# A fused attention and expert kernel: expert steps in two waves, and the attention product ahead of the weight transposes

## The chip, the cores and the metric

One core of a Trainium2 chip runs the whole program: TensorE for matrix products, VectorE and ScalarE for work on tiles, GpSimd for powers and for DMAs with computed addresses, SyncE for the other DMAs, and 16 DMA engines that all queues share. The metric is device time in microseconds, median of the runs.

## What is computed

Four batches of 1024 tokens of width 256. First attention over channels (the 256 by 256 scores are a product over the sequence), then a block of 16 experts, of which each token takes four:

```python
x = x + _layernorm(_L0_attn_ref(_layernorm(x), Wq, Wk, Wv, Wo))
x = x + _layernorm(_L0_ffn_ref(_layernorm(x), norm_w, gate_w, gate_b, w1, b1, w2, b2))

def _L0_ffn_ref(x, ...):
    t = xf * jax.lax.rsqrt(jnp.mean(xf * xf, axis=-1, keepdims=True) + EPS) * norm_w
    vals, idx = jax.lax.top_k(t @ gate_w.T + gate_b, TOP_K)
    G = zeros(M, E) with softmax(vals) at idx
    h = jnp.einsum('mh,eoh->emo', t, w1) + b1[:, None, :]
    a = jnp.minimum(h[..., ::2], LIMIT)
    b = jnp.clip(h[..., 1::2], -LIMIT, LIMIT)
    act = a * jax.nn.sigmoid(ALPHA * a) * (b + 1.0)
    y = jnp.einsum('emi,edi->emd', act, w2) + b2[:, None, :]
    return x + jnp.einsum('me,emd->md', G, y)
```

## The kernel before

**Front.** `front(i, side)` handles one batch on every engine: batch 0, then a loop over batches 1 and 2, then batch 3. TensorE: `turn_weights` transposes a third of an expert's raw weights (12 per batch, n = 0 to 11, through banks 6 and 7), `attend` is the attention product, `gram_of` and `scores_of` start the attention of the next batch, `logits_of` gives the routing logits, `ranks_of` the place of each token within its expert. ScalarE takes the squares of the attention output and of the new x, and copies the high half of each turned weight; VectorE subtracts the low half (`low_weights`, which counts `w_low`), norms, adds, chooses experts. `turn_weights(i, n)` waits for `w_low` of n - 2. A raw weight buffer is loaded again by SyncE when `w_low` shows that it is free.

**Powers.** The two norms of a front go over GpSimd: VectorE writes the variance (`var_eps`), GpSimd raises it to -1/2 (`power`, line 490), VectorE goes on with the result: `attention_added` adds the attention output to x (line 1143), `u_of` writes u (line 1159), the input of the routing.

**Rows.** Eight row tiles per batch (j = 0 to 7) are staged by ScalarE (high half) and VectorE (`stage_rows`, lines 1220 to 1222), and GpSimd scatters each in four DMAs to `expert_rows` in HBM, one region per expert (`scatter`, line 507). Rows 0 and 1 go at the end of the batch's own front, rows 2 to 7 in the next one. GpSimd's order in a front is: scatter row 2 of the batch before, power, scatter row 3, power, scatter rows 4 to 6, power for the next norm, scatter row 7, scatter rows 0 and 1 of this batch.

**Between.** After the last batch: counts per expert, a table of steps (which expert, which row), biases per step; SyncE writes a pad of 256 empty rows behind each of 17 regions (line 384) at places that depend on the counts, and loads b2 (line 388). It then waits for all scatters.

**Experts.** 79 steps of 256 rows. SyncE per step (`load_tile`): reads the row and the expert from the table, waits until step s - 4 is done with its buffer, loads the tile transposed (line 405), waits until the result of step s - 8 is sent, loads its marks (line 409), every fourth step a bias block. TensorE: `first` (line 996), then `second` of step s - 2 (line 1009). GpSimd adds the results to HBM in two indirect DMAs a step (`send`, line 553) with a bounds check, since tiles may hold empty rows. Four result buffers. The end sums the results, adds the b2 part and takes the last norm.

Of the kernel before, what the change touches and what calls it, by code (L numbers as in the profile page):

```python
# [53 lines left out]
def moe_block(nc, x, wq, wk, wv, wo, norm_w, gate_w, gate_b, w1, b1, w2, b2, out):  # L54
# [13 lines left out]

    FIRST, SECOND = 0, 2
# [18 lines left out]
    with ExitStack() as ctx:  # L88
# [26 lines left out]
        zero_rows = sb("zero_rows", [P, ROW])  # L115
        step_at = sb("step_at", [1, SPAN], I32)
        step_row = sb("step_row", [1, SPAN], I32)
        step_mark = sb("step_mark", [1, SPAN], I32)
        pad_row = sb("pad_row", [1, E + 1], I32)
# [31 lines left out]
        square_out = sb("square_out", [P, 2, D], BF16)  # L151
# [3 lines left out]
        tile_i = sb("tile_i", [E, 1], I32)  # L155
        tiles = sb("tiles", [E, 1], BF16)
        tiles_less = sb("tiles_less", [E, 1], BF16)
        tiles_to = sb("tiles_to", [E, 2])
        step_no = sb("step_no", [E, SPAN])
        pad_f = sb("pad_f", [1, E + 1])  # L160
        pad_base = sb("pad_base", [1, E + 1])
# [13 lines left out]
        passed, here, step_f = (xnT[0:n, m * SPAN:(m + 1) * SPAN] for m, n in enumerate((E, E, 1)))  # L175
        passed = passed.bitcast(BF16)[:, 0:SPAN]
        xnT, gram, prod, mixer = (v.rearrange("p (c d) -> p c d", c=C) for v in (xnT, gram, prod, mixer))
        probs = gram
        uT = uT.rearrange("p (r n) -> p r n", r=2)
# [30 lines left out]
        bias_raw, bias_rows = (raw1[0:E, 1].rearrange("p c n -> p (c n)")[:, i * O:(i + 1) * O] for i in range(2))  # L210
# [10 lines left out]
        pads_written = sem("pads_written")  # L221
        tile_loaded = [sem(f"tile_loaded{i}") for i in range(DATA)]
# [52 lines left out]
        passed_ready = sem("passed_ready")  # L275
        unit_biases_ready = sem("unit_biases_ready")
        steps_done = sem("steps_done")
        step_biases_done = sem("step_biases_done")
        step_biases_ready = sem("step_biases_ready")
# [30 lines left out]
        counts_row, counts_col, tiles_ahead = bank[5][0:1, 0:E], bank[5][0:E, E:E + 1], bank[5][0:E, E + 1:E + 2]  # L310
        step_expert, step_skip = bank[5][0:1, P:P + SPAN], bank[5][0:1, 2 * P:2 * P + SPAN]
# [24 lines left out]
        def _(sp):  # L336
# [32 lines left out]
            sp.wait_ge(zeros_ready, 1)  # L369
            for of in sums:  # L370
                sp.dma_start(of.rearrange("(p n) d -> p n d", p=P),
                             zero_rows[:, 0:D].unsqueeze(1).to_broadcast([P, N // P, D])).then_inc(sums_zeroed, 16)
            with sp.Fori(1, E // 2) as k:
                for r in range(2):
                    load_expert(k * 2 + r, r)


            sp.wait_ge(w_low, 3 * E)
            sp.dma_start(bias_raw, b1).then_inc(b1_loaded, 16)

            sp.wait_ge(pad_ready, 1)
            with sp.Fori(0, E + 1) as e:
                at = sp.value_load(pad_row[0:1, bass.ds(e, 1)], min_val=0, max_val=ROW_MAX)
                sp.dma_start(rows[bass.ds(at, T), :].rearrange("(p n) d -> p n d", n=2),
                             zero_rows[:].unsqueeze(1).to_broadcast([P, 2, ROW])).then_inc(pads_written, 16)
# [4 lines left out]
            sp.wait_ge(tables_ready, 1)  # L390
            sp.wait_ge(step_biases_ready, 1)
            sp.wait_ge(pads_written, 16 * (E + 1))
            for j in range(TB):
                sp.wait_ge(rows_sent[j], 16 * TOP * B)
# [21 lines left out]

            for c in range(RING):
                load_tile(0, c)
            with sp.Fori(1, ROUNDS - 1) as m:
                for c in range(RING):  # L420
                    load_tile(m, c)
# [40 lines left out]
        def _(pool):  # L462
# [16 lines left out]
            pool.memset(of_no_token[:, :, 1], 0.0).then_inc(consts, 1)  # L479
            pool.iota(of_no_token[:, :, 0].bitcast(I32), pattern=[[0, E]], base=N,  # L480
                      channel_multiplier=0).then_inc(consts, 1)
            pool.iota(step_no[:], pattern=[[1, SPAN]], base=0, channel_multiplier=0,
# [997 lines left out]
```

## Time and profile before

| | |
|---|---|
| three runs | 665.02, 667.31, 674.26 us; median 667.31 |
| the profiled execution | 667.96 us, its span in the trace 666.2 us |
| TensorE products | 529.1 us busy, 79% |
| VectorE | 480.2 us, 72% |
| GpSimd | 449.2 us, 67% |
| ScalarE | 313.4 us, 47% |
| DMA | 101.20 MB, mean 152 GB/s |
| mean granted clock of TensorE | 0.885 |

Times in the trace count from the start of the span. A row of a timeline gives start, duration, engine, line and operation; a bracket at its end is the idle time of the engine ahead of it and what ended that. A wait for several semaphores is put down to the one that came last.

### The profile page before, as it was taken

The page shows a single profiled execution, that of the slowest core. Times are in us where ns is not written, and L with a number is a line of the kernel's source. Part 1 is how long each engine was busy: PE and PEld are TensorE (multiplying, and loading weights), DVE is VectorE, ACT ScalarE, POOL GpSimd, SP SyncE. Part 2 cuts the span into 40 slices and gives each one's busy share as a digit, 9 for nine tenths or more (in the row PEclk, how much of TensorE's full clock was granted, in tenths as well). Part 3 has the DMA queues.
Part 4 walks back from the last instruction along what each step waited for, and adds up shares of the span by engine and source line. Part 5 has one row for each costly group of instructions (what it writes and reads, how often), then busy time and mean ns, then how long its engine had stood idle before and what let it go on. Part 6 is the DMA issues. An engine that isn't in the chain of part 4 may idle for free.

```text
span 666.2 us, 15525 instructions
## 1 busy us (share of the span) xinstructions
PE 529.1 (79%) x3923; PEld 454.7 (68%) x3924; DVE 480.2 (72%) x1286; ACT 313.4 (47%) x665; POOL 449.2 (67%) x364
## 2 busy tenths in 40 slices
PE   0889789689774540099999999999999999983973
PEld 0777667567663520088888888888888888872752
DVE  5236847947835660179989999999999999983675
ACT  1146346436345240035555555555555555554662
POOL 2001268768677677828878888888888878885773
PEclk9999779969766555589999999999999999996997
DMA  6991163453463357549998899998999899903783
GB/s 223 316 370 56 53 196 136 142 197 128 145 193 124 123 196 289 162 87 127 129 120 130 119 136 138 127 128 130 124 134 128 122 131 127 129 4 94 262 260 141
DMA packets 167524, 101.20 MB, mean 152 GB/s; under 512 B 118944, under 2 KB 153136, under 8 KB 167488
## 3 DMA queue, kind: packets, MB, share of 16 engines
q1 hardware_dynamic: 138592, 65.06, 41.1%
q0 software_dynamic: 28896, 35.70, 28.0%
q8 instruction: 17, 0.28, 0.2%
q14 instruction: 19, 0.16, 0.1%
HBM read 26.57 MB, written 57.18 MB: 126 GB/s over the span
## 4 chain that ended last, share of the span: by engine, by line
PE 55%; DVE 10%; SPq 9%; DMA 8%; issue 7%; POOL 7%; ACT 3%; DVEq 0%; ACTq 0%; POOLq 0%
PE bank L996 25%; PE bank L1009 13%; PE bank L874 5%; POOL expert_rows L507 5%; DMA W<-result_sums 4%; SPq L405 3%; PE bank L831 3%; PE bank L840 2%; PE bank L895 2%; DVE W L1234 2%; DMA raw<-in_L_ffn_w 2%; PE bank L934 2%; SPq L409 1%; SPq L401 1%; SPq L400 1%
## 5 line engine op out<-in xcount | busy, mean ns | idle before, releaser
L553 POOL DMA_INDIRECT result_sums<-area,marks x158 | 258.7, 1637 | 65.1 <-issue 29.2
L996 PE MATMUL bank<-area,W 128*128 128x256 f16 x1896 | 221.9, 274 | 37.2 <-DMA area<-expert_rows 37.2
L996 PEld LDWEIGHTS bank<-area,W 128*128 x1896 | 186.1, 98 | 60.9 <-issue 38.1
L507 POOL DMA_INDIRECT expert_rows<-stage,row_i x128 | 126.2, 986 | 59.1 <-issue 35.2
L1365 DVE TENSOR_SCALAR area<-bank,bias_ring 128x256 f32<-128x256 f32 x316 | 137.8, 477 | 18.5 <-PE bank L996 9.6
L1009 PE MATMUL bank<-W,area 128*128 x948 | 116.4, 273 | 1.3 <-ACT area L745 1.3
L1009 PEld LDWEIGHTS bank<-W,area 128*128 128x128 f16 x948 | 92.6, 98 | 12.6 <-issue 1.9
L745 ACT ACTIVATE area<-bank,marks 128x256 f32<-128x256 f32 x158 | 74.2, 473 | 43.3 <-PE bank L1009 41.3
L596 ACT ACTIVATE area<-area 128x512 f16<-128x512 f32 x79 | 49.8, 630 | 72.1 <-DVE area L1385 70.5
L735 ACT ACTIVATE area<-area 128x512 f32<-128x512 f32 x79 | 49.8, 630 | 61.9 <-DVE area L1365 61.2
L490 POOL TENSOR_TENSOR rstd_both<-var_eps,pow_half 128x8 f32<-128x8 f32 (+1 forms) x21 | 31.1, 1483 | 70.1 <-DVE var_eps L1105 60.3
L934 PE MATMUL bank<-ident,raw 128*128 128x128 f32 x192 | 40.2, 369 | 28.2 <-DVE W L1234 18.0
L1385 DVE SCALAR_TENSOR_TENSOR area<-area 128x512 f32<-128x512 f32 x79 | 54.7, 692 | 8.2
L1381 DVE SCALAR_TENSOR_TENSOR area<-area 128x512 f32<-128x512 f32 x79 | 54.7, 692 | 2.7
L934 PEld LDWEIGHTS bank<-ident,raw 128*128 128x128 f32 x192 | 30.9, 191 | 35.5 <-DVE W L1234 18.5
L1373 DVE TENSOR_TENSOR area<-area 128x512 f16<-128x512 f32 x79 | 53.9, 682 | 0.7 <-ACT area L596 0.7
L596 ACT ACTIVATE area<-bank 128x512 f32<-128x512 f32 x48 | 27.1, 597 | 51.7 <-PE bank L831 20.3
L650 ACT ACTIVATE W<-bank,norm_scaled 128x512 f16<-128x512 f32 x32 | 21.6, 688 | 31.6 <-PE bank L934 31.6
L576 POOL TENSOR_TENSOR W<-W 128x256 f32<-128x256 f32 x32 | 23.4, 756 | 15.4 <-DMA W<-result_sums 15.3
L874 PE MATMUL bank<-area 128*128 128x256 f32 x128 | 33.2, 425 | 0.0
L840 PE MATMUL bank<-area 128*128 128x256 f32 x128 | 30.4, 398 | 3.5 <-DVE area L1124 3.5
L874 PEld LDWEIGHTS bank<-area 128*128 128x128 f32 x128 | 27.7, 220 | 4.6
(157 smaller groups left out, 588.8 us busy)
## 6 DMA issues: line engine op xcount, KB each, us to landing
raw<-in_L_ffn_w SPq DMA_DIRECT2D x32, 256.0 KB, 3.4
result_sums<-zero_rows SPq DMA_DIRECT2D x2, 4096.0 KB, 21.2
W<-result_sums SPq DMA_DIRECT2D x32, 256.0 KB, 4.7
expert_rows<-zero_rows SPq DMA_DIRECT2D x17, 288.0 KB, 2.6
X<-in_L_attn_x SPq DMA_DIRECT2D x8, 512.0 KB, 5.2
raw<-in_L_ffn_w SPq DMA_DIRECT2D x32, 128.0 KB, 3.6
out<-W SPq DMA_DIRECT2D x8, 512.0 KB, 3.8
result_sums<-area,marks POOLq DMA_INDIRECT x158
```

What stands on the lines that cost most here:

```text
L507: pool.indirect_dma_start(rows, bass.IndirectOffsetOnAxis(ap=row_i[:, side, j * TOP + k:j * TOP + k + 1], axis=0), stage[:, j, :], None).t ...
L553: pool.indirect_dma_start(sums[c % 2], bass.IndirectOffsetOnAxis(ap=marks[:, c, h, 0:1].bitcast(U32), axis=0), y_t[:, c % RESULTS, h, :], ...
L596: return act.activation(to, of, ACT.Copy)
L745: act.activation(y_t[:, c % RESULTS, h, :], bank[4 + h][:, 0:D], ACT.Copy, scale=marks[:, c % RING, h, 1:2]).then_inc(y_ready, 1)
L874: last = pe.matmul(halves(j // 2)[j % 2], xnT[:, c, j * P:(j + 1) * P], mixer[:, c, :], start=(c == 0), stop=(c == C - 1))
L934: last = pe.transpose(to[:, c * D + q * P:c * D + (q + 1) * P], of, ident[:, :])
L996: last = pe.matmul(to, of, uT2[:, c % DATA, 2 * u_part + h, :], start=(n == 1), stop=(n == 3 * C))
L1009: last = pe.matmul(to, act_hl[:, c % 2, C * a_part + h, t * P:(t + 1) * P], W[:, bass.ds(at + (2 * W1PART + w_part * W2PART + h * D), D)], ...
L1365: last = dve.tensor_scalar(to[:, r, i * T:(i + 1) * T], h[:, i * T:(i + 1) * T], bias_ring[:, slot, C * k + i:C * k + i + 1], most * H_SCA ...
L1373: dve.tensor_tensor(act_hl[:, c % 2, C:2 * C].rearrange("p k t -> p (k t)"), b_t[:, c % 2, :], act_hl[:, c % 2, 0:C].rearrange("p k t -> p ...
L1381: dve.scalar_tensor_tensor(out=b_t[:, r, :], in0=b_t[:, r, :], scalar=(1.0 - LIMIT) * H_SCALE, in1=a_t[:, r, :], op0=ALU.max, op1=ALU.mult ...
L1385: dve.scalar_tensor_tensor(out=b_t[:, r, :], in0=b_t[:, r, :], scalar=A_SCALE / H_SCALE ** 2, in1=sig_t[:, r, :], op0=ALU.mult, op1=ALU.mu ...
```

## The change

The expert steps are split in two waves. Wave 0 is 32 steps that contain only full tiles of batches 0 to 2 (12288 choices fill at least 32 tiles of 256). Wave 1 is the other 47, with what wave 0 left and batch 3. Each wave has its own tables; those of wave 0 are made inside the front of batch 3, those of wave 1 between the first expert steps on TensorE and VectorE. SyncE loads b1 early, pads the last region early, starts the tiles when batches 0 to 2 have landed, loads b2 behind tile 7, and writes one of the 16 other pads behind each of tiles 8 to 23. GpSimd scatters row tiles 0 to 3 of batch 3, then after the sends of each of steps 0 to 15 one of the 16 DMAs that are left; the sends of wave 0 have no bounds check. `ffn_scales` goes behind rounds 4 to 7, the b2 split into the last round. In every front the attention product goes ahead of turns 0 and 1, with the squares, the staging of rows 2 to 4 and the drains of weights 0 to 3 moved behind the requests for power.

```diff
 (SyncE)
-            sp.wait_ge(w_low, 3 * E)
-            sp.dma_start(bias_raw, b1).then_inc(b1_loaded, 16)
-            sp.wait_ge(pad_ready, 1)
-            with sp.Fori(0, E + 1) as e:
...
-            for n in range(P // E):
-                sp.dma_start(b2_f[n * E:(n + 1) * E, :], b2).then_inc(b2_loaded, 16)
-            for j in range(TB):
-                sp.wait_ge(rows_sent[j], 16 * TOP * B)
+            sp.wait_ge(tables_ready, 1)
+            for j in range(TB):
+                sp.wait_ge(rows_sent[j], 16 * TOP * (B - 1))
             for c in range(RING):
                 load_tile(0, c)
+            sp.wait_ge(w_low, 3 * E)
+            for n in range(P // E):
+                sp.dma_start(b2_f[n * E:(n + 1) * E, :], b2).then_inc(b2_loaded, 16)
+            sp.wait_ge(pad_ready, 1)
+            with sp.Fori(1, 1 + E // RING) as m:
+                for c in range(RING):
+                    load_tile(m, c)
+                    pad((m - 1) * RING + c)
 (GpSimd)
+            for m in range(EARLY_ROUNDS):
+                for c in range(RING):
+                    send(m, c, full=True)
+                    if AHEAD + m * RING + c < TB * TOP:
+                        scatter_last(AHEAD + m * RING + c)
 (ScalarE, front)
-                high_weights(i, 0)
-                high_weights(i, 1)
-                staging(2)
                 for j in range(TB):
                     square(i, side, j)
+                staging(2)
+                high_weights(i, 0)
+                high_weights(i, 1)
 (TensorE, front)
+                attend(i)
+                if not next_batch:
+                    count_rows(0)
                 turn_weights(i, 0)
                 turn_weights(i, 1)
-                attend(i)
 (VectorE, front)
-                fill(2, (0, 1))
-                attention_added(i, 3 * i + 3, lambda: fill(3, (2, 3)))
-                u_of(i, side, 3 * i + 4, next_batch, lambda: fill(4))
+                attention_added(i, 3 * i + 3, lambda: fill(2, (0, 1)))
+                if not next_batch:
+                    tiles_of(0)
+                def fill_two():
+                    fill(3, (2, 3))
+                    fill(4)
+                u_of(i, side, 3 * i + 4, next_batch, fill_two)
 (VectorE, first round of the experts)
+                if c == 1:
+                    tiles_of(1)
+                elif c == 4:
+                    here_of(1)
+                elif c == 6:
+                    rows_of(1)
 (VectorE, last round)
                 step(ROUNDS - 1, c)
+                split_b2(c)
```

VectorE, start of a front in the loop, before. `stage` is the staging of a row of the batch before, `W` the drain of a turned weight, `var_eps` the request for a power, `X` the addition of the attention:

```order
L1124 TENSOR_SCALAR area<-X,mv,rstd_both 128x256 x8
L1220 TENSOR_TENSOR stage<-area,stage 128x256
L1221 COPY stage<-token 128x16
L1222 COPY stage<-dense 128x16
L1234 SCALAR_TENSOR_TENSOR W<-bank,norm_scaled,W 128x512 x2
L1105 TENSOR_SCALAR var_eps<-squares 128x8
L1220 TENSOR_TENSOR stage<-area,stage 128x256
```

The same place after:

```order
L1191 TENSOR_SCALAR area<-X,mv,rstd_both 128x256 x8
L1172 TENSOR_SCALAR var_eps<-squares 128x8
L1287 TENSOR_TENSOR stage<-area,stage 128x256
L1288 COPY stage<-token 128x16
L1289 COPY stage<-dense 128x16
L1301 SCALAR_TENSOR_TENSOR W<-bank,norm_scaled,W 128x512 x2
L1210 SCALAR_TENSOR_TENSOR X<-bank,rstd_both,X 128x256 x8
L1217 TENSOR_SCALAR var_eps<-squares 128x8
L1219 TENSOR_SCALAR ffn_rstd<-squares 128x8
L1287 TENSOR_TENSOR stage<-area,stage 128x256
```

Each staging of a row, which used to stand ahead of a request, now stands behind it.

TensorE at the same place, before (`L934` are weight turns, `L874` the attention product, `L840` the Gram product of the next batch):

```order
L934 MATMUL bank<-ident,raw 128x128 x8
L874 MATMUL bank<-area 128x256 x16
L934 MATMUL bank<-ident,raw 128x128 x8
L840 MATMUL bank<-area 128x256 x16
L851 MATMUL bank<-ident,area 128x128 x16
```

And after (`L976`, `L916` and `L882`):

```order
L916 MATMUL bank<-area 128x256 x16
L976 MATMUL bank<-ident,raw 128x128 x16
L882 MATMUL bank<-area 128x256 x16
L893 MATMUL bank<-ident,area 128x128 x16
L873 MATMUL bank<-wks,area 128x256 x4
```

The first two turns have gone from ahead of the product to behind it; four turns now stand between it and the Gram product.

SyncE between two tile loads of the loop before (`area` is the tile, `marks` its gates and tokens):

```order
L405 DMA_TRANSPOSE area<-expert_rows 128x4x256
L409 ISA
L409 DMA marks<-expert_rows 128x2x2
L400 ISA
L400 TENSOR_LOAD step_row
L400 ISA x2
L401 REGISTER_ALU
L401 TENSOR_LOAD step_mark
```

The same after, for tiles 8 to 23:

```order
L411 DMA marks<-expert_rows 128x2x2
L394 ISA
L394 TENSOR_LOAD pad_row
L394 ISA x2
L395 ISA
L395 DMA expert_rows<-zero_rows 256x1x288
L402 ISA
L402 TENSOR_LOAD step_row
L402 ISA x2
L403 REGISTER_ALU
L403 TENSOR_LOAD step_mark
```

A read of the pad's place and one DMA of 288 KB have come in between.

## Rows read from the trace of the kernel before

**Rows 1.** Timeline, VectorE, front of batch 3: start, duration, line, idle before
```profile
208.30 0.29 DVE L1150 TENSOR_SCALAR var_eps<-squares 128x8 f32<-128x8 f32 x1 [1.36 <-ACT square_out L664]
...
208.61 0.43 DVE L1220 TENSOR_TENSOR stage<-area,stage 128x256 f16<-128x256 f32 x1
...
210.60 2.70 DVE L1159 TENSOR_SCALAR area<-X,x_mean,rstd_both 128x256 f32<-128x256 f32 x8 [1.40 <-POOL rstd_both L490]
...
239.72 0.69 DVE L1234 SCALAR_TENSOR_TENSOR W<-bank,W 128x512 f16<-128x512 f32 x1 [0.98 <-ACT W L650]
```
**Rows 2.** Timeline, TensorE, first expert steps and step 14
```profile
282.44 10.33 PE L996 MATMUL bank<-area,W 128*128 128x256 f16 x72 [36.16 <-DMA area<-expert_rows]
...
338.49 2.81 PE L996 MATMUL bank<-area,W 128*128 128x256 f16 x24 [0.83 <-DMA area<-expert_rows]
```
**Rows 3.** The chain that ended last: start, duration, what (steps 23 and 24)
```profile
275.01 2.45 DMA expert_rows<-stage,row_i
...
374.16 2.62 PE bank L996 x24
...
378.09 2.62 PE bank L996 x24
```
**Rows 4.** Windows: busy PE, PEld, DVE, ACT, POOL; clock; DMA share; GB/s
```profile
250.00:260.00 10.00, 0.00 (x0) 0.00 (x0) 0.00 (x0) 0.00 (x0) 7.56 (x9) 0.50 0.81 295
450.00:500.00 50.00, 50.00 (x461) 44.81 (x459) 46.38 (x91) 28.28 (x52) 41.57 (x26) 1.00 0.94 129
```
**Rows 5.** Timeline, SyncE's queue, from the pads to tile 14
```profile
242.14 28.24 SPq L384 DMA_DIRECT2D expert_rows<-zero_rows  x17
270.59 4.06 SPq L388 DMA_DIRECT2D raw<-in_L_ffn_b  x8
278.84 1.36 SPq L405 DMA_TRANSPOSE area<-expert_rows  x1
...
307.22 1.25 SPq L405 DMA_TRANSPOSE area<-expert_rows  x1
...
332.06 1.25 SPq L405 DMA_TRANSPOSE area<-expert_rows  x1
```
**Rows 6.** Timeline, SyncE's queue, tiles 16 and 40
```profile
339.80 1.26 SPq L405 DMA_TRANSPOSE area<-expert_rows  x1
...
431.89 1.26 SPq L405 DMA_TRANSPOSE area<-expert_rows  x1
```
**Rows 7.** Timeline, TensorE, fronts of batch 0 (49.01) and batch 2
```profile
49.01 7.07 PE L840 MATMUL bank<-area 128*128 128x256 f32 x32
...
138.06 1.97 PE L934 MATMUL bank<-ident,raw 128*128 128x128 f32 x8 [2.73 <-DMA raw<-in_L_ffn_w]
139.82 9.04 PE L874 MATMUL bank<-area 128*128 128x256 f32 x32
```
**Rows 8.** Timeline, GpSimd, front of batch 2
```profile
142.50 0.96 POOL L507 DMA_INDIRECT expert_rows<-stage,row_i  x1 [0.82 <-DVE stage L1222]
...
156.80 1.89 POOL L490 TENSOR_TENSOR rstd_both<-var_eps,pow_half 128x8 f32<-128x8 f32 x1
```
**Rows 9.** Timeline, GpSimd, last scatter of batch 2
```profile
232.65 0.96 POOL L507 DMA_INDIRECT expert_rows<-stage,row_i  x1 [0.30 <-issue]
```
**Rows 10.** Timeline, VectorE, front of batch 2
```profile
156.42 0.29 DVE L1150 TENSOR_SCALAR var_eps<-squares 128x8 f32<-128x8 f32 x1 [1.36 <-ACT square_out L664]
...
159.09 2.86 DVE L1159 TENSOR_SCALAR area<-X,x_mean,rstd_both 128x256 f32<-128x256 f32 x8 [1.76 <-PE bank L851]
...
163.42 0.69 DVE L1129 TENSOR_REDUCE row_max<-bank 128x2 f32<-128x512 f32 x1 [0.97 <-PE bank L831]
...
170.16 0.29 DVE L1170 TENSOR_TENSOR logits<-bank,gate_b_all 128x128 f32<-128x128 f32 x1 [0.78 <-PE bank L895]
```
**Rows 11.** The page's head
```profile
span 666.2 us, 15525 instructions
```
**Rows 12.** One line's instructions: GpSimd's sends, ns min/median/max
```profile
L553 POOL DMA_INDIRECT result_sums<-area,marks x158: 1536/1543/2059, 296.4 to 606.5; - x158
```

More of the change, by code:

```diff
@@ L524, in front @@
                     scatter(i - 1, 1 - side, 7)
-                for j in range(2):
-                    scatter(i, side, j)
+                if next_batch:
+                    for j in range(2):
+                        scatter(i, side, j)
             power(1, 1)
@@ L534, in _, with scatter_last, send @@
             front(B - 1, (B - 1) % 2, next_batch=False)
-            for j in range(2, TB):
-                scatter(B - 1, (B - 1) % 2, j)
-            for b in range(B):
-                ffn_scales(b)
-            pool.wait_ge(step_biases_done, 1)
-            pool.memset(gate_quarters[:, :, 3, 1, :], 0.0).then_inc(gate_parts_zeroed, 1)
-            def send(m, c):
+            last_side = (B - 1) % 2
+            def scatter_last(n):
+                j, k = divmod(n, TOP)
+                if k == 0:
+                    pool.wait_ge(staged, TB * (B - 1) + j + 1)
+                    apart(pool)
+                scatter_choice(last_side, j, k, last_rows_sent)
+            def send(m, c, full=False):
                 if not live(m * RING + c):
@@ L679, in front @@
                 high_weights(i, 3)
-                for j in range(TB):
-                    square(i, side, TB + j)
                 staging(4)
@@ L1029, in _ @@
                 step(0, c)
-            with pe.Fori(1, ROUNDS - 1) as m:
+                if c == 1:
+                    count_rows(1)
+                elif c == 3:
+                    count_tiles(1)
+                elif c == 6:
+                    spread_steps(1)
+            with pe.Fori(1, EARLY_ROUNDS) as m:
+                for c in range(RING):
+                    step(m, c)
+            pe.wait_ge(tables_ready, 2)
+            with pe.Fori(EARLY_ROUNDS, ROUNDS - 1) as m:
                 for c in range(RING):
@@ L1256, in front @@
                 gates_of(i)
+                if not next_batch:
+                    rows_of(0)
                 places_of(i, side)
@@ L1348, in _ @@
-            for n, q in enumerate((P // 4, P // 2, P // 2)):
-                rest, part_rows = b2_f[q:q + P // 4, :], b2_parts[q:q + P // 4, :]
-                link(dve.tensor_tensor(rest, rest, part_rows, ALU.subtract))
-                if n < 2:
-                    link(dve.tensor_copy(part_rows, rest))
-                else:
-                    dve.tensor_copy(part_rows, rest).then_inc(b2_ready, 1)
+            for j in range(2, TB):
+                stage_rows(B - 1, (B - 1) % 2, j)
+            dve.wait_ge(staged, TB * B)
```

268 lines of the change are left out of this document (158 added, 110 removed).

## Prediction

> **What bounds the kernel now.** I read the busy tenths in slices first: the products fill nearly every slice except three in the middle. The order of time around them then shows three stages. In the front (to 240 us) four batches go through attention and routing. The last weight half is drained by VectorE from 239.72 on [rows 1]. Then TensorE stands still 36.16 us and waits for the first expert tile, 282.44 [rows 2]. The last stage of 79 expert steps is bound by TensorE: from one first product to the next it takes 378.09 - 374.16 = 3.93 us [rows 3], and TensorE is busy 50.00 of 50 us in it [rows 4].
>
> What fills the gap? Two queues. GpSimd issues the last batch's 32 scatters; the last one starts at 275.01 and lands 2.45 us later [rows 3]. SyncE pads 17 regions in 28.24 us and then loads b2 in 4.06 us [rows 5]. The tile load follows at 278.84. So the end is set by GpSimd's queue, and SyncE's is nearly as long.
>
> One thing more matters later. In the expert stage SyncE is not waiting for TensorE. Tile 16 is issued at 339.80 and tile 40 at 431.89 [rows 6]: 3.84 us per tile, against 3.93. And step 14 had to wait 0.83 us for its tile [rows 2], so its lead was nothing there. A free engine would run as far ahead as its buffers let it, so those 3.84 us are mostly what it takes to issue a tile.
>
> **The change, part by part.** The expert stage starts with 32 steps on rows of batches 0 to 2. 16 scatters and the 16 pads that depend on counts move into it, the b2 load too; ffn_scales and the b2 split as well. In the front the attention product goes ahead of weight turns 0 and 1.
>
> *Front, batch 0.* Nothing is scattered here. TensorE's Gram product of the next batch started at 49.01 [rows 7], right after turns 2 and 3. Now these turns wait until ScalarE and VectorE have drained turns 0 and 1, which come only behind the attention product: two turns and two drains of 0.69 us [rows 1] one after the other, about 2.9 us later. It carries through: +2.9.
>
> *Front, batches 1 and 2.* The product no longer waits for the raw weights and turns 0 and 1: it starts 2.73 + 139.82 - 138.06 = 4.5 us sooner [rows 7]. But look where the rows of the batch before are now staged. GpSimd's program is unchanged: scatter row 2, power, scatter row 3, power. Before, row 2 was staged early and its four scatters (from 142.50 on) lay under the attention product [rows 8]. Now VectorE stages it after it has asked for the power. So the power stands behind a copy of ScalarE and three short VectorE instructions (0.43 for the longest [rows 1], about 1.0 together), the wake of GpSimd (0.82 [rows 8]) and four scatters of 0.96 + 0.30 [rows 9] less the last gap: 1.0 + 0.8 + 4.8 = 6.6 us, less 0.3 for what VectorE did meanwhile. Net at this power: 6.3 - 4.5 = +1.8.
>
> The second power has the same trap and no gain to set against it. Before, VectorE asked at 156.42 and wrote u from 159.09, 2.67 us later [rows 10]. Now row 3 is staged after that request: 0.9 + 0.8 + 4.9 for staging, wake and scatters, and 1.9 for the power itself (1.89 [rows 8]) make 8.5 us, +5.8. VectorE had idled 0.97 and 0.78 us further down [rows 10]; that absorbs 1.7. So +4.1, and with the first +5.9 a batch, 11.8 for both.
>
> *Front, batch 3.* +1.8, and at the second power 8.5 instead of 210.60 - 208.30 = 2.3 [rows 1]: +6.2, with no idle time behind it to absorb it. All in all 2.9 + 11.8 + 1.8 + 6.2 = +22.7 us at u of the last batch. The last weight drain then ends near 240.4 + 22.7 + 1 (six short instructions for the first table) = 264.
>
> *Start of the experts.* The first tile needs the scatters of batch 2. Their last starts at 232.65 [rows 9], now at 255.4; it lands 2.45 later, and SyncE takes 1.4 us from there to the tile load (277.46 to 278.84 [rows 3, 5]): tile 0 is issued at 259.2 instead of 278.84. TensorE starts at 264, 18 us sooner than at 282.44.
>
> *Behind it, SyncE's queue.* Tiles 0 to 7 take what they took: tile 8 was issued 307.22 - 278.84 = 28.4 us after tile 0 [rows 5]. The b2 load is put in here: +4.1. Tile 8 is then issued at 291.7 and TensorE would want it at 264 + 31.5 = 295.6 (eight steps at 3.93), with a load of about 5 us between: the lead is gone. From there each of 16 tiles brings a pad: 28.24 / 17 = 1.66 us in its own loop [rows 5]; without that loop's jump I take 1.6. So SyncE takes 3.84 + 1.6 = 5.44 us per tile where TensorE needs 3.93, 87.0 us for 16. From issue to first product I take 5.0, the middle of 3.6 (tile 0) and 6.4 (tile 14, 332.06 to 338.49) [rows 2, 5].
>
> *Sum.* Step 24 starts at 259.2 + 28.4 + 4.1 + 87.0 + 5.0 = 383.7, against 378.09 before [rows 3]: +5.6 us. From there the pads are over and the pace is TensorE's again, in both kernels. The second wave's tables are small and ready 60 us ahead; cost 0. The b2 split was free in the gap; it is now seven short instructions in the last round, at most 7 x 0.43 = 3.0 us, at least nothing, since VectorE leaves about 0.3 us a step (46.38 busy of 50 [rows 4]). I take 0.5. ffn_scales lies in GpSimd's queue in wave 2, where it has time. Total +6.1: span 666.2 [rows 11] to 672.3, the profiled execution 667.96 to 674.1. That execution is 0.65 above the median of the three, 667.31; on the median it is **673**.
>
> Unseen costs. A full send has no bounds check; I bound it by 0.96 (a scatter [rows 9]) and 1.54 (a send [rows 12]), plus 0.30 each. Two of these and one scatter in steps 0 to 15 make 3.8 to 5.0 us a step; both lie under SyncE's 5.44, and the four result buffers hold the first eight steps. So either end costs 0. The small products for wave 2 in TensorE's first round lie under the same wait.
>
> **Rivals.**
> *The pads hide.* If SyncE's 3.84 was mostly waiting, tile and pad fit in 3.93 and step 24 starts 95.6 us after 264, at 360: -18, about 650. For it: the first eight tiles took only 3.5 us each. Against it: even 3.5 + 1.6 is above 3.93. It would need a tile of 2.3 us. With the DMA engines as the limit (below) it is nearer 655. Chance 0.13.
>
> *The powers do not wait.* If GpSimd's scatters were not in the way, batch 3's u would come some 25 us sooner than I say: about 645. The program order speaks against it. Chance 0.07.
>
> *TensorE's clock (slower).* In steps 8 to 23 TensorE idles 1.5 of 5.4 us. In the gap its granted clock was 0.50, in the full stage 1.00 [rows 4], which are 1.2 and 2.4 GHz. At the lower level a step takes 7.86 us. Above 5.44 this decides: 16 steps all at it cost 39 us (712), half of them 19 (692). Against it: a step at the low level leaves no idle time, so it should not last. Chance 0.12.
>
> *The DMA engines.* In the gap, ten us with six pads and eight scatters kept the 16 engines busy 0.81 of the time; the steady stage is at 0.94 already [rows 4]. 16 pads and some scatters are then 21 us of engines more, 1.3 a step on 3.7: 5.0 us, just under SyncE's 5.44. If they cost a third more in each other's company, steps take about 6.3, +15 us: 688. The Trainium skill, page DMA: Bandwidth & Descriptors, section Issuing engines are not separate DMA queues, says that transfers issued from any engine run on the same 16 engines and interleave. [...] Here it would set 5.0 us a step instead of 3.93 even if SyncE were free. The trace agrees as far as it goes: the share rises from 0.81 with one kind of traffic to 0.94 with the other. Chance 0.10.
>
> **How the numbers follow.** SyncE as the bound with a longer front 0.55, its own range 662 to 682 (pads 1.5 to 1.66 us, load 3.6 to 6.4, front +-5); the rivals 0.13, 0.07, 0.12, 0.10; 0.03 for something else. The measurement tells 2% from no change, 13 us: 654 and 681. Faster: most of the first two rivals, 0.16. Slower: clock, DMA and a rest of the first case, 0.24. Same: 0.60. The range 650 to 690 leaves out the second rival and the clock's worse half.
>
> **What would show it.** Right: the first product of the expert stage near 264; pads between tile loads, 5.4 us apart, and in steps 8 to 23 a wait of TensorE for the tile in each; GpSimd's power starting right behind four scatters in each front; u of batch 3 near 233. Wrong: no waits in steps 8 to 23 (first rival), a front that ends near 240 or before (second), a granted clock far below 1.00 between 300 and 385 us (third), pads that land much later than 2.6 us (fourth).

## The result and the profile after

The changed kernel takes **692.3 us** (median of 4, 688.92 to 696.97) against 667.16 for the one before in the same session: ratio 1.0381, 95% interval 1.033 to 1.0433. It is slower, 19 us more than the 673 forecast and 2.3 above the top of the range. Some executions are disturbed by several us: all ratios leave them out, and the traces of E11 and E12, which are of such executions, are not read. The page of the changed kernel, its span, the busy line, three of the rows of tenths and the chain by engine:

```profile
span 688.2 us, 15436 instructions
...
PE 545.4 (79%) x3939; PEld 459.2 (67%) x3940; DVE 482.9 (70%) x1301; ACT 308.3 (45%) x664; POOL 457.6 (66%) x366
...
PE   1878787876872568986877899999999998972974
...
POOL 2001165754773757788888688888888888786764
...
DMA  7991152362372437999999899977968687831784
...
PE 37%; SPq 16%; DVE 14%; issue 12%; POOL 10%; DMA 6%; ACT 4%; POOLq 0%; DVEq 0%; ACTq 0%
```

The same row of TensorE in the kernel before:

```profile
PE   0889789689774540099999999999999999983973
```

The two empty slices are gone. Instead there is a low place earlier, at the 2 (slice 13, from 206 us), and the first wave reads 8 9 8 6 8 7 7 8 where the full stage reads 9. The page ends 22.0 us later. POOL's row reads 8 nearly throughout the expert stage.

**The front.** VectorE and then GpSimd in the front of batch 3 (columns as in [rows 1]):

```profile
209.78 0.17 DVE L1172 TENSOR_SCALAR var_eps<-squares 128x8 f32<-128x8 f32 x1 [7.30 <-ACT area L710]
...
217.96 3.23 DVE L1210 SCALAR_TENSOR_TENSOR X<-bank,rstd_both,X 128x256 f32<-128x256 f32 x8 [5.89 <-POOL rstd_both L516]
...
222.55 0.17 DVE L1217 TENSOR_SCALAR var_eps<-squares 128x8 f32<-128x8 f32 x1 [0.95 <-ACT area L710]
...
230.83 2.70 DVE L1226 TENSOR_SCALAR area<-X,x_mean,rstd_both 128x256 f32<-128x256 f32 x8 [5.53 <-POOL rstd_both L516]
```

```profile
211.49 0.95 POOL L529 DMA_INDIRECT expert_rows<-stage,row_i  x1 [3.56 <-DVE stage L1289]
...
215.28 0.96 POOL L529 DMA_INDIRECT expert_rows<-stage,row_i  x1 [0.30 <-issue]
216.26 1.67 POOL L516 TENSOR_TENSOR rstd_both<-var_eps,pow_half 128x8 f32<-128x8 f32 x1
224.27 1.04 POOL L529 DMA_INDIRECT expert_rows<-stage,row_i  x1 [6.34 <-DVE stage L1289]
...
228.14 0.96 POOL L529 DMA_INDIRECT expert_rows<-stage,row_i  x1 [0.30 <-issue]
229.12 1.67 POOL L516 TENSOR_TENSOR rstd_both<-var_eps,pow_half 128x8 f32<-128x8 f32 x1
```

VectorE asks for the power at 209.78 and GpSimd starts it at 216.26, after the row's four scatters; the second time 222.55 and 229.12. VectorE stands still 5.89 and 5.53 us. In [rows 1] request and u were 2.3 us apart, here 8.3. The fronts of batches 1 and 2 show the same two waits. So u of batch 3 comes at 230.83 instead of 210.60.

**The first wave.** SyncE's queue, then TensorE (columns as in [rows 5] and [rows 2]):

```profile
258.11 1.35 SPq L407 DMA_TRANSPOSE area<-expert_rows  x1
...
285.78 3.71 SPq L427 DMA_DIRECT2D raw<-in_L_ffn_b  x8
...
291.18 1.27 SPq L407 DMA_TRANSPOSE area<-expert_rows  x1
...
320.45 1.27 SPq L407 DMA_TRANSPOSE area<-expert_rows  x1
321.99 2.19 SPq L411 DMA_DIRECT2D marks<-expert_rows  x1
325.37 0.59 SPq L395 DMA_DIRECT2D expert_rows<-zero_rows  x1
328.19 1.27 SPq L407 DMA_TRANSPOSE area<-expert_rows  x1
...
384.59 1.39 SPq L407 DMA_TRANSPOSE area<-expert_rows  x1
```

```profile
262.43 5.83 PE L1053 MATMUL bank<-area,W 128*128 128x256 f16 x29 [2.87 <-DMA area<-expert_rows]
...
383.56 2.79 PE L1053 MATMUL bank<-area,W 128*128 128x256 f16 x24 [1.36 <-DMA area<-expert_rows]
...
388.55 1.70 PE L1053 MATMUL bank<-area,W 128*128 128x256 f16 x14 [0.89 <-DMA area<-expert_rows]
...
541.83 2.78 PE L1053 MATMUL bank<-area,W 128*128 128x256 f16 x24
545.67 1.48 PE L1066 MATMUL bank<-W,area 128*128 x12 [1.06 <-ACT area L787]
...
607.74 2.78 PE L1053 MATMUL bank<-area,W 128*128 128x256 f16 x24
```

Tiles 8 to 24 are issued (384.59 - 291.18) / 16 = 5.84 us apart. From step 9 to step 24 TensorE is seen to wait for its tile at the start of every step but one (383.56 and 388.55 are two of these waits). Step 24 starts at 388.55, 10.5 us later than in [rows 3]. That stays about 10.5 until step 63 (541.83). Then a new wait comes in, for ScalarE at 545.67, which in turn waits for a free result buffer, and the last step's first product starts at 607.74; before it was 590.14, so +17.6.

The table of stretches for the wave and for the full stage (columns as in [rows 4]):

```profile
300.00:350.00 50.00, 35.79 (x293) 28.80 (x290) 31.27 (x60) 18.55 (x35) 41.73 (x28) 0.93 1.02 171
...
400.00:450.00 50.00, 50.00 (x460) 44.82 (x459) 46.28 (x90) 28.04 (x52) 41.85 (x27) 1.00 0.98 131
```

TensorE is busy 35.79 of 50 us among the pads at a granted clock of 0.93, and fully busy again from 400 on.

**The end.** Who is behind ScalarE's buffers? GpSimd, which sends them. First send, one ffn_scales and last send of the changed kernel, then first and last send of the kernel before:

```profile
278.11 1.62 POOL L588 DMA_INDIRECT result_sums<-area,marks  x1 [1.36 <-issue]
...
462.39 1.55 POOL L591 DMA_INDIRECT result_sums<-area,marks  x1 [0.30 <-issue]
463.40 2.71 POOL L523 TENSOR_TENSOR ffn_rstd<-ffn_rstd,pow_half 128x8 f32 x1
466.29 0.20 POOL L525 TENSOR_TENSOR ffn_bias<-x_mean_neg,ffn_rstd  x1 [0.17 <-POOL ffn_rstd L523]
467.58 1.64 POOL L591 DMA_INDIRECT result_sums<-area,marks  x1 [1.09 <-ACT area L787]
...
630.28 1.55 POOL L591 DMA_INDIRECT result_sums<-area,marks  x1 [0.30 <-issue]
```

```profile
296.41 1.68 POOL L553 DMA_INDIRECT result_sums<-area,marks  x1 [12.15 <-ACT area L745]
...
606.52 1.54 POOL L553 DMA_INDIRECT result_sums<-area,marks  x1 [0.30 <-issue]
```

The first send is 18.3 us sooner, but first to last now takes 352.2 us instead of 310.1. TensorE's 78 steps at 3.93 need 307. Before, GpSimd just kept up with that. Its sends in the page of the kernel before:

```profile
L553 POOL DMA_INDIRECT result_sums<-area,marks x158 | 258.7, 1637 | 65.1 <-issue 29.2
```

The mean send is 1.637 us, not the median 1.543 of [rows 12]. With 0.30 of gap behind each, 158 of them fill 306 of the 310.1 us: two sends take 3.87 us of a step's 3.93. Now 16 scatters lie between the sends (21.8 us with their gaps) and four ffn_scales: 462.39 to 467.58 is 5.19 us where two sends are 1.87 apart, so 3.3 more. The next two cost 3.3 as well and the last 2.7, 12.6 for the four. With 311 us of sends that is 345 us of work in a stretch of 352.2.

### The profile page after: what moved, and what is told of

It is laid out like the page before. It is cut to its first block, busy times and chain, and to the rows that moved or that the text cites. A ratio compares the mean times of both kernels' runs of the same rounds, so it can differ in the third digit from the quotient of the medians.

```text
span 688.2 us, 15436 instructions
## 1 busy us (share of the span) xinstructions
PE 545.4 (79%) x3939; PEld 459.2 (67%) x3940; DVE 482.9 (70%) x1301; ACT 308.3 (45%) x664; POOL 457.6 (66%) x366
## 4 chain that ended last, share of the span: by engine, by line
PE 37%; SPq 16%; DVE 14%; issue 12%; POOL 10%; DMA 6%; ACT 4%; POOLq 0%; DVEq 0%; ACTq 0%
PE bank L1053 14%; PE bank L1066 7%; PE bank L916 4%; SPq L407 4%; POOL result_sums L591 4%; POOL expert_rows L529 4%; SPq L403 2%; PE bank L882 2%; SPq L411 2%; PE bank L937 2%; PE bank L873 2%; SPq L402 2%; DVE area L1441 2%; DMA W<-result_sums 2%; ACT area L710 2%
## 5 line engine op out<-in xcount | busy, mean ns | idle before, releaser
L1053 PE MATMUL bank<-area,W 128*128 128x256 f16 x1896 | 225.7, 277 | 28.7 <-DMA area<-expert_rows 28.2
L529 POOL DMA_INDIRECT expert_rows<-stage,row_i x128 | 127.9, 999 | 83.5 <-DVE stage L1289 50.9
L591 POOL DMA_INDIRECT result_sums<-area,marks x94 | 156.2, 1662 | 32.3 <-issue 18.8
L588 POOL DMA_INDIRECT result_sums<-area,marks x64 | 107.4, 1679 | 26.5 <-issue 14.2
L787 ACT ACTIVATE area<-bank,marks 128x256 f32<-128x256 f32 x158 | 71.9, 471 | 60.4 <-PE bank L1066 34.1
L976 PE MATMUL bank<-ident,raw 128*128 128x128 f32 x192 | 39.2, 356 | 25.5 <-DVE W L1301 24.0
L976 PEld LDWEIGHTS bank<-ident,raw 128*128 128x128 f32 x192 | 29.0, 183 | 33.1 <-DVE W L1301 27.3
L882 PE MATMUL bank<-area 128*128 128x256 f32 x128 | 32.5, 418 | 3.5 <-DVE area L1191 3.5
L882 PEld LDWEIGHTS bank<-area 128*128 128x128 f32 x128 | 27.0, 214 | 7.9 <-issue 3.6
L916 PE MATMUL bank<-area 128*128 128x256 f32 x128 | 31.5, 409 | 0.7 <-ACT area L642 0.7
```

Of the source, the lines that this page charges most:

```text
L529: pool.indirect_dma_start(rows, bass.IndirectOffsetOnAxis(ap=row_i[:, side, j * TOP + k:j * TOP + k + 1], axis=0), stage[:, j, :], None).t ...
L588: pool.indirect_dma_start(sums[c % 2], to, of, None, compute_op=ALU.add).then_inc(result_sent[c], 16)
L591: pool.indirect_dma_start(sums[c % 2], to, of, None, bounds_check=last_token, oob_is_err=False, compute_op=ALU.add).then_inc(result_sent[c ...
L787: act.activation(y_t[:, c % RESULTS, h, :], bank[4 + h][:, 0:D], ACT.Copy, scale=marks[:, c % RING, h, 1:2]).then_inc(y_ready, 1)
L882: last = pe.matmul(halves(4)[h], turn_of(side, j)[:, h * P:(h + 1) * P], turn_of(side, j), start=(j == 0), stop=(j == TB - 1))
L916: last = pe.matmul(halves(j // 2)[j % 2], xnT[:, c, j * P:(j + 1) * P], mixer[:, c, :], start=(c == 0), stop=(c == C - 1))
```

## The experiments

Each ratio below is to the kernel before on the same chip. The experiments ran on two chips, so differences between the medians of two rows are good to a few us only. Times of events come from the one profiled execution.

| run | median us | ratio (95%) | tile 0 / tile 24 issued | first / last send |
|---|---|---|---|---|
| before | 667.31 | | 278.84 / 370.51 | 296.41 / 606.52 |
| after | 692.30 | 1.0381 (1.033-1.0433) | 258.11 / 384.59 | 278.11 / 630.28 |
| E1 ffn_scales moved | 683.57 | 1.0269 (1.0193-1.0344) | 257.75 / 383.47 | 277.64 / 621.36 |
| E2 old front order | 672.23 | 1.0105 (1.0058-1.0152) | 236.56 / 360.98 | 256.03 / 607.81 |
| E3 powers first | 667.44 | 1.0029 (0.9985-1.0073) | 235.38 / 360.71 | 254.32 / 607.91 |
| E4 before + new front | 682.83 | 1.0276 (1.0196-1.0356) | 296.73 / 387.12 | 313.36 / 620.74 |
| E5 pads on ScalarE | 685.42 | 1.031 (1.0249-1.0372) | 256.20 / 366.83 | 276.66 / 626.28 |
| E7 E3 + E1 | 654.66 | 0.9847 (0.9795-0.99) | 235.01 / 360.36 | 254.18 / 595.55 |
| E9 E7 + b2 load late | 655.14 | 0.9855 (0.9815-0.9895) | 234.30 / 356.03 | 253.68 / 594.36 |
| E8 E9 + pads on ScalarE | 657.82 | 0.9889 (0.985-0.9928) | 240.24 / 348.21 | 258.99 / 601.56 |
| E10 E7 + b2 split early | 657.60 | 0.9892 (0.9856-0.9929) | 240.29 / 364.17 | 259.38 / 600.51 |
| E13 E7 + old front order | 661.78 | 0.9954 (0.9919-0.999) | 238.14 / 363.45 | 257.17 / 601.41 |
| E14 E8, ffn_scales in the front | 655.13 | 0.9828 (0.9775-0.988) | 240.47 / 349.58 | 259.41 / 596.66 |
| E15 E3, ffn_scales in the front | 653.18 | 0.9837 (0.9799-0.9874) | 235.20 / 359.80 | 253.95 / 593.46 |

The profiled executions of E8, E10 and E14 are 3 to 4 us late already at u of batch 0, where nothing in the programs differs from E7, E9 and E15. Their row of granted clock shows where that comes from, here E7's and then E10's (the third digit, 33 to 49 us):

```profile
PEclk9989878779976569999899999999999999996998
```

```profile
PEclk9959879968877559998998999999999999995898
```

From 41 to 46 us the granted clock was 0.50, the lower level of 1.2 GHz, in E8, E10 and E14, and 1.00 in the traces of all others read here. Eight products of 1.99 us took 3.78 there, and the attention product 9.15 instead of 7.17. The engine had done much the same in both groups before, so the cause stays open. This shifts everything behind it. So below I compare first to last send, and ratios.

**E3: the powers ahead of the scatters.**

```
+                power(3 * i + 3)
                 if last_batch:
                     scatter(i - 1, 1 - side, 2)
-                power(3 * i + 3)
+                power(3 * i + 4)
                 if last_batch:
-                    scatter(i - 1, 1 - side, 3)
-                power(3 * i + 4)
-                if last_batch:
-                    for j in range(4, 7):
+                    for j in range(3, 7):
```

> The kernel after, with one edit in GpSimd's program: in the front each of the two powers stands ahead of the scatters of rows 2 and 3 instead of behind them. Theory (powers wait behind four scatters, 6 us each): both powers start within 1.5 us of VectorE's request, u of the last batch between 203 and 213 us instead of 230.83, the whole 18 to 27 us sooner, 665 to 674. Rival 1 (the front is late because squares, drains and turns now stand one behind the other on ScalarE and VectorE, not because of GpSimd): u at 226 or later, 687 or more. Rival 2 (GpSimd's 32 scatters of a batch then fill its queue and the next batch's tail waits for them): u near 218, 680.

667.44 us: 25 less than the changed kernel (3.5% by the ratios), from two powers moved. GpSimd, then VectorE, in the front of batch 3:

```profile
197.97 1.67 POOL L516 TENSOR_TENSOR rstd_both<-var_eps,pow_half 128x8 f32<-128x8 f32 x1 [2.06 <-DVE var_eps L1170]
199.84 1.04 POOL L529 DMA_INDIRECT expert_rows<-stage,row_i  x1 [0.20 <-issue]
...
203.70 0.96 POOL L529 DMA_INDIRECT expert_rows<-stage,row_i  x1 [0.30 <-issue]
204.76 1.67 POOL L516 TENSOR_TENSOR rstd_both<-var_eps,pow_half 128x8 f32<-128x8 f32 x1
```

```profile
204.50 0.17 DVE L1215 TENSOR_SCALAR var_eps<-squares 128x8 f32<-128x8 f32 x1 [0.96 <-ACT area L708]
...
207.06 2.86 DVE L1224 TENSOR_SCALAR area<-X,x_mean,rstd_both 128x256 f32<-128x256 f32 x8
```

The power starts 0.26 us behind its request, and VectorE no longer waits at all ahead of u. It comes at 207.06, 23.8 us sooner than in the changed kernel. Both rivals named there fall.

**E2: the front's order of before, the waves kept** (turns 0 and 1 ahead of the product on TensorE, the matching order on ScalarE, and on VectorE):

```
-                attention_added(i, 3 * i + 3, lambda: fill(2, (0, 1)))
+                fill(2, (0, 1))
+                attention_added(i, 3 * i + 3, lambda: fill(3, (2, 3)))
...
-                u_of(i, side, 3 * i + 4, next_batch, fill_two)
+                u_of(i, side, 3 * i + 4, next_batch, lambda: fill(4))
```

> The kernel after, with the front's order of before on TensorE, ScalarE and VectorE (weight turns 0 and 1 ahead of the attention product, row 2 staged ahead of the power's request); the two waves stay. Theory (the new order costs the front 20 us): u of the last batch near 211 us as in before, TensorE's first expert product near 242 instead of 262.43, everything behind it 20 us sooner, 672. Rival (the front's delay is hidden by the first wave's SyncE and scatters, so the sooner start is given back): first product near 242 but step 24 less than 8 us sooner, 685 or more.

672.23 us, as the theory said; tile 24 is 23.6 us sooner, so nothing of it is given back. **E4** is the mirror, only the front changed on the kernel before:

> The kernel before, with the new order of the front alone (attention product ahead of weight turns 0 and 1, squares and staging moved with it); one wave of expert steps as before. Theory: u of the last batch near 231 us, the last weight drain near 259, the gap as long as before, so 20 us slower: 687. Rival (the gap hides it, since tile 0 waits for GpSimd and SyncE and not for the front): less than 8 us slower, 675 or less.

682.83 us, and the gap stays:

```profile
300.16 4.09 PE L996 MATMUL bank<-area,W 128*128 128x256 f16 x22 [35.94 <-DMA area<-expert_rows]
```

The front shifts the gap by 17.7 us and doesn't shrink it (36.16 in [rows 2]). So the front alone costs 17 to 20 us by these two, and the waves alone, with the front's order of before, 1.05%.

**E1: ffn_scales out of the loop of sends.**

```
                     if AHEAD + m * RING + c < TB * TOP:
                         scatter_last(AHEAD + m * RING + c)
+                    elif m == 2 and c % 2 == 1:
+                        ffn_scales(c // 2)
...
-                ffn_scales(m - EARLY_ROUNDS)
```

> The kernel after, with GpSimd's four ffn_scales taken out of the send loop of rounds 4 to 7 and put between the sends of round 2, where a step lasts 5.8 us and two sends take 3.7. Theory (GpSimd falls behind from round 4 on, because each ffn_scales takes 3.6 to 4.4 us of a queue that is full with sends): TensorE no longer waits for result buffers behind step 63, the last send starts about 13 us sooner, near 617 instead of 630.28 us of the span; 692 becomes 679. Rival (GpSimd is late for another reason: the sends themselves have grown, or the b2 split holds VectorE up in the last round): the waits from step 63 on stay and the time stays within 3 us of 692.

683.57 us, 8.7 less where 13 were expected. The last send:

```profile
621.36 1.55 POOL L591 DMA_INDIRECT result_sums<-area,marks  x1 [0.30 <-issue]
```

First to last send is 343.7 us instead of 352.2. TensorE's first products are 3.93 us apart from step 27 to the last one, so the late waits for result buffers are gone, as the theory said. ScalarE's last eight steps still take 2.3 us more in all; E10 shows that this is the b2 split. The last send comes 20.5 us behind the last step's first product (600.82 to 621.36), where it was 16.4 before: GpSimd is still late, which fits that less than 13 us came back. **E7** puts E1 and E3 together:

> The kernel after, with two edits together: GpSimd's powers ahead of the scatters in the front, and ffn_scales between the sends of round 2 instead of in the rounds 4 to 7. Theory (two separate costs, 25 us at the front and 9 us at the end): 658, the sum of what each gave alone. Rival (with the front gone, GpSimd is late at the end for its sends alone, so moving ffn_scales gives nothing on top): 665 or more.

654.66 us: 12.8 less than E3 alone, and 3 below the sum forecast. The rival is out, the two costs are separate, and this version beats the kernel before by 1.5%.

**E5: the pads from ScalarE,** one behind each of its steps 8 to 23, off SyncE's queue:

```
+            def pad(e):
+                at = act.value_load(pad_row[0:1, bass.ds(e, 1)], min_val=0, max_val=ROW_MAX)
+                act.dma_start(rows[bass.ds(at, T), :].rearrange("(p n) d -> p n d", n=2),
+                              no_token).then_inc(pads_written, 16)
```

> The kernel after, with the 16 pads of steps 8 to 23 issued by ScalarE (one behind each of its steps, register load included) and no longer by SyncE; the same bytes at about the same time. Theory (SyncE's time to issue a tile and a pad, 5.84 us, sets the steps): tiles 8 to 24 are issued 3.9 to 4.2 us apart, step 24's first sigmoid comes 22 to 29 us sooner than 390.98 us, and GpSimd (two sends and a scatter, 4.8 us a step until step 15) gives part of it back: 670 to 676. Rival (the 16 DMA engines are what is full there, so moving the issue frees nothing): tiles stay 5.2 us or more apart, step 24 less than 8 us sooner, 684 or more.

The time is the rival's, the tiles are neither's. Tiles 8 to 24 came (366.83 - 289.55) / 16 = 4.83 us apart instead of 5.84 (tile 8 was at 289.55). Yet the time only fell to 685.42, and the intervals of the two ratios overlap. The 17.8 us won at tile 24 were lost again by the last send, which is 4.0 us sooner. Its stretch among the pads:

```profile
300.00:350.00 50.00, 43.23 (x374) 36.30 (x373) 37.97 (x73) 20.88 (x41) 41.47 (x29) 0.97 1.14 193
```

GpSimd shows 41.47 of 50, as in the full stage: with a gap of 0.3 behind each of its 29 instructions that is 50. The 16 engines show a share of 1.14, where it was 1.02 in the changed kernel. ScalarE, which now issues the pads, is in the chain too: each pad takes 0.56 us of its queue. So three resources could set these steps. **E12** doubles the pads' traffic, from ScalarE again, the second copy into memory that nobody reads:

> Pads issued by ScalarE as before (685.42 us, steps 8 to 24 4.87 us apart), and behind each pad a second DMA of the same bytes into memory that nobody reads: the pads' traffic doubled, SyncE untouched. Theory A (with the pads off SyncE, GpSimd's queue of two sends and a scatter sets those steps): they stay under 5.2 us apart, the time within 5 us of 685. Theory B (the 16 DMA engines set them): 1.3 us more a step, 6.0 or more, the time 695 or more.

The ratio is 1.0436 (1.0362 to 1.051) against 1.031 for E5. 1.3% of 665 is 8.4 us, 0.5 a pad, between the two theories, and the intervals touch. So doubling the traffic costs far less than 1.3 us a pad. Even the 0.5 isn't shown to be the DMA engines': E12 also doubles what ScalarE issues, and one such issue is 0.56 us of its queue. No run separates the two. **E11** put all 32 scatters ahead of the first send:

> The kernel after, with all 32 scatters of the last batch ahead of the first send, none between the sends. Theory A (SyncE needs 5.84 us for a tile and a pad whatever else runs): tiles 8 to 24 stay 5.8 us apart. Theory B (of those 5.84, 0.4 us are the scatters' and sends' company on the DMA engines): 5.5 us or less while the scatters are gone, step 24 near 385. In both the first send comes 20 us later, near 298, and steps 4 to 8 wait for result buffers; since GpSimd then works off two sends of 3.7 us in steps of 5.8, it has caught up by step 24, and the whole stays within 6 us of 692.

The ratio is 1.05 (1.043 to 1.057), about 8 us worse than the changed kernel by the ratios (the intervals just touch), where I expected at most 6 either way. That fits a GpSimd that can't catch up with sends that start 20 us later, but no trace of it is read. Whether scatters lengthen SyncE's interval it leaves open. The tile intervals of the changed kernel speak for it, no more than that: 6.06 us for tiles 8 to 16 with scatters about, 5.62 for tiles 16 to 24 without (issues at 291.18, 339.66, 384.59).

**E9 and E10: two small moves on E7.** E9 puts the b2 load behind the tiles of round 3, E10 the b2 split into round 2.

> As e8 but with the pads left on SyncE: powers ahead of the scatters, ffn_scales in round 2, the b2 load behind the tiles of round 3. Theory (b2's 4.1 us stood on SyncE's chain between tiles 7 and 8): 4 us less than with powers and ffn_scales alone, 654. Rival (step 8 had lead enough over b2): the same as without, within 1 us. Against e8 it shows what the pads' place alone is worth once the rest is mended: 18 us by theory, under 8 us by the DMA engines.

> Powers ahead of the scatters and ffn_scales in round 2 (654.66 us so far), and now the b2 split on VectorE in round 2, where TensorE waits for tiles anyway, instead of in the last round. Theory (the split's seven instructions of 0.7 us hold the last steps up, since VectorE has 0.3 us left in each): steps 71 to 78 lose their extra time, 2 to 4 us less, 651 to 653. Rival (the last steps wait for GpSimd's sends, not for VectorE): within 1 us of 654.7.

Both bring nothing. In E9 tile 24 is 4.3 us sooner; then the eight loads stand ahead of tile 32, and there the lead is 0.6 us (388.11 against 388.74). In E10 ScalarE's last steps are 3.93 us apart, where those of E1 and E7 took 2.3 us more in all; but first to last send is 341.1 us, as in E7 (341.4). So the split did hold VectorE and ScalarE up, under the cover of GpSimd's queue.

**E8 and E14: is it GpSimd?** E8 has all four edits; E14 is E8 with three ffn_scales in the front, where GpSimd waits for VectorE anyway:

```
+                if last_batch:
+                    ffn_scales(i - 1)
                 power(3 * i + 3)
```

> The kernel after, with four edits together: powers ahead of the scatters, ffn_scales in round 2, pads from ScalarE, the b2 load behind the tiles of round 3. Theory (each of these terms is separate, until GpSimd's queue is the bound: from a first send near 254 us 16 steps at 4.8, four ffn_scales of 3 and 63 steps at 3.7 make 322, so the last send is at 576 and 58 us follow): span 634, time 636. Rival (the DMA engines then set steps 8 to 23 at 5 us or more): the last send near 588 or later, 647 or more.

> As with all four edits (657.82 us: powers ahead, pads from ScalarE, the b2 load late), but the ffn_scales of batches 0 to 2 go into GpSimd's front, where it waits for VectorE ahead of the first power; only the last batch's stays in round 2. Nothing of SyncE, TensorE or the traffic changes. Theory (between its first and its last send GpSimd's queue is full, 342.6 us with 1.4 us idle in the run with all four edits, and so sets the end): three ffn_scales of 2.9 us leave it, first to last send 334 us or less, 649 to 651. Rival (the DMA engines or the late tiles set the end, GpSimd only follows): within 3 us of 657.8.

E8 is no better than E9, though its tile 24 is 7.8 us sooner: first to last send took 342.6 us, where I had worked out 322. A send takes 1.67 us on the mean and 0.30 behind it, and I had taken 3.7 for two. With these means 158 sends, 16 scatters and four ffn_scales come to some 343 us, so the queue was full from end to end. First and last send of E14:

```profile
259.41 1.62 POOL L580 DMA_INDIRECT result_sums<-area,marks  x1 [0.31 <-issue]
...
596.66 1.55 POOL L583 DMA_INDIRECT result_sums<-area,marks  x1 [0.30 <-issue]
```

337.2 us, 5.3 less, and the ratio falls from 0.9889 to 0.9828 (their intervals overlap). Neither forecast is met: first to last send was to be 334 or less and the time 649 to 651, and 655.13 lies within the rival's 3 us. But nothing of SyncE or the traffic differs, so the 5.3 us speak for GpSimd's queue. About 9 us were taken out; the 64 sends of wave 0 took 1.71 us on the mean instead of 1.67, which is 2 us of the rest. **E15** does this to E3, with the pads left on SyncE:

> The kernel after with powers ahead of the scatters, and the ffn_scales of batches 0 to 2 in GpSimd's front; pads and b2 load stay where the change put them, on SyncE. Theory (GpSimd was only 2 to 3 us behind TensorE at the end of the version with powers and ffn_scales in round 2, 654.66 us, and SyncE's pads set steps 8 to 23): 651 to 654. Rival (the front pays for it, 2.9 us in each of three batches ahead of the power that VectorE waits for): 658 or more.

653.18 us, 0.9837 (0.9799 to 0.9874). The front doesn't pay: u of batch 3 is at 206.85, and 206.66 in E7. But first to last send is 339.5 us, only 1.9 less than in E7 for the same 9 us taken out. In E7 sends, scatters and ffn_scales with their gaps fill the whole stretch (some 342 us); in E15 they are about 334, so the queue has a few us to spare and something else begins to set the end. **E13** is E7 with the old front order:

> Powers ahead of the scatters and ffn_scales in round 2, but with the front's order of before on TensorE, ScalarE and VectorE: what the attention product's new place is worth by itself once GpSimd no longer holds it up. Theory (it is 2 to 4 us sooner with the new order, as the last u at 207.06 us against 209.13 with the old order suggests): 656 to 659 with the old order. Rival (the new order is worth nothing or costs, since its first batch is 3 us longer): 652 to 655.

661.78 us, so with the powers first the front's new order is worth 1.1% of the time, more than the 2 to 4 us forecast. The traces show u of batch 3 at 209.22 instead of 206.66, tile 0 3.1 us later and the last send 5.9. The idea of the front was good; the power's place spoilt it.

## Why the prediction was wrong

- **The front: right in its mechanism.** Forecast +22.7 us at u of batch 3, measured +20.2 (230.83 against 210.60). The delay of the first power was put at 6.6 us and is 6.5, the second's time from request to u at 8.5 and is 8.3. E3 shows the cause by undoing it. The rival in which the powers do not wait is out. Batch by batch the forecast was 2.9, 5.9, 5.9 and 8.0 us, and it came out at 4.4, 5.8, 5.9 and 4.0, so the total is a little better than its parts. In batch 3 the attention product had waited longer than I took from batch 2: it came 7.7 us sooner against the batch's start (200.92 against 192.36, where u of batch 2 is 16.2 later), not 4.5. In batch 0 products at the lower clock cost 1.4 us (3.37 instead of 1.99), which no term foresaw.
- **Start: right.** Tile 0 at 259.2, measured 258.11; TensorE's first product 264, measured 262.43; tile 8 at 291.7, measured 291.18. Luck has a small part: u was 2.5 us sooner than forecast, tile 0 only 1.1.
- **SyncE's 5.44 us per tile and pad: right in kind, too small.** It was 5.84, so 6.4 us more over 16 tiles. I took 3.84 from the full stage and 1.6 from the pads' own loop; together the two took 0.4 longer. From issue to product I took 5.0 and it was 388.55 - 384.59 = 3.96. Step 24 came 10.5 us late, not 5.6: 4.9 of the miss. E5 shows that the issue is one limit, worth 1.0 us a tile there.
- **"ffn_scales lies in GpSimd's queue in wave 2, where it has time": this step failed.** It was a term put at nothing, and GpSimd had no such time. Two sends a step are 3.87 us of TensorE's 3.93 at the mean send of 1.637. I had taken the median, 1.54 [rows 12]; even by that two are 3.7, and the sum was never made. I priced GpSimd only under SyncE's 5.44, in steps 0 to 15, and never asked whether it could catch up afterwards. Steps 24 to 78 took 7.1 us more than before (17.6 - 10.5), where I had 0.5 for the b2 split. From the last step's first product to the end of the span 4.4 more: 688.2 - 607.74 = 80.46 against 666.2 - 590.14 = 76.06. All of that lies ahead of the last send, which comes 22.5 us behind the last first product where it was 16.4. Together 11.0 us of the miss. E1 takes 8.7 back with that one edit, and its first products keep to 3.93 us to the end, so the 0.5 for the b2 split was not seen in them. What E1 keeps behind step 24 is 1.8 us of waits for tiles in steps 24 to 26 and 2.4 behind the last first product. That the 16 scatters are the reason of the latter is argued from the queue's load; no run takes them out alone.
- **The sum.** 4.9 + 11.0 = 15.9 us, the span's 22.0 less the 6.1 forecast. The remaining 3.4 of 692.3 - 673 are that the profiled execution of the changed kernel lies 2.3 below its median, where the one before lay 0.65 above, and rounding.
- **The rivals.** The clock: granted 0.93 from 300 to 350 us, so it had a small part, not the 0.50 of the gap. The DMA engines: I gave 5.0 us a step with SyncE free, and E5 has 4.83. The Trainium skill, page DMA: Bandwidth & Descriptors, section Issuing engines are not separate DMA queues, says that DMAs started from several engines run on the same 16 DMA engines, and that spreading them saves only the sequencer's time to start them. E5 agrees as far as it goes: the move saved 1.0 us of issue a tile and did not bring tiles to 3.93, and the share of the 16 engines there was 1.14. The shares of 0.81 and 0.94 that I had called agreement were of two stretches with different traffic and tested nothing. GpSimd's queue was full in E5's stretch too, and doubling the pads cost 0.5 us each, below the 1.3 a step that I had taken. What holds E5 at 4.83, the DMA engines, GpSimd or ScalarE, stays open.
- **The range** ended at 690 because the DMA rival gave 688 and no case had GpSimd as the bound after the first wave. The 688 was itself a slip: a third more on the 1.3 us of pads and scatters makes steps of 5.4 us, and a third more on the whole 5.0 makes 6.7, 20 us more and 693. Neither makes 6.3.

## What to carry to other kernels

Before calling work on an in-order queue free, add up that queue's whole load between its first and its last necessary operation and hold it against the engine that sets the pace: here 3.87 us of sends against 3.93, in which 34 us of scatters and ffn_scales had no room. Take the mean of an instruction for such a sum and not the median: 1.64 and 1.54 us here, 15 us over 158 sends. When a request and its answer cross two engines, look at what stands ahead of the answer in the other engine's program: four scatters ahead of each of two powers in three fronts cost about 25 us of 692, and moving two lines gave them back. A transfer moved to a freer queue can still be worth little when another queue is as full.

## What the hardware showed that I had not expected

- The same power on 128x8 values took 1.67 us in the front and 2.26 to 2.72 among the sends, and after three of the four ffn_scales the next send started 1.27 to 1.29 us after the short multiply began.
- Sends without the bounds check took no less: 64 of them 1679 ns on the mean, the 94 with it 1662.
- A scatter of 0.96 us took up to 1.49 among sends (in E1), and a load of marks once took 2.19 us to issue, where it is 0.38 to 0.41 at nearly all tiles around it.
- TensorE's granted clock fell to 0.50 from 41 to 46 us in three of the traces and not in the others, with the same program there: 3 to 4 us of the whole.
